# Another order of the last batches, a bank of their own for the last head means, and filler products

## The diff under test

The calls of the last batches are put in another order on TensorE, VectorE and ScalarE. VectorE's `far_rows` moves from before batch 7's first mask to after `scale_output(7)`, and TensorE's `far_inputs` and `near_inputs(6)` move behind `output_projection(7)`. `head_means` now runs the products of the denominators first and that of the squares last, for every batch; for batch 7 it writes bank F0 instead of bank C. `warm(n)` runs n products of 128 x 128 by 128 x 256 into bank F1, which nothing reads.

```diff
@@ -158,6 +158,9 @@
         def side(hh):
             return hh % 2 * HP + hh // 2
 
+        def means_bank(b):
+            return C if b < B - 1 else F0
+
         block = ctx.enter_context(nc.Block())
 
 
@@ -251,6 +254,10 @@
                                                 embT[:, c, b * IMG:(b + 1) * IMG], ident)
                 x.then_inc(sem["emb_ps"], 1)
 
+            def warm(n):
+                for _ in range(n):
+                    mm(ps[:, F1, 0:D], ident, wf2s[:, 0:D])
+
             def turn(o, src, done):
                 for t in range(2):
                     for k in range(KD):
@@ -418,15 +425,17 @@
                 x.then_inc(sem["ov_ps"], 1)
 
             def head_means(b):
-                pe.wait_ge(sem["sq"], b + 1)
-                mm(ps[:, C, 0:4 * R], const("headmean", P), flat(sq[:, :, :]), True, False)
+                bank = means_bank(b)
+                if b < B - 1:
+                    pe.wait_ge(sem["sq"], b + 1)
                 pe.wait_ge(sem["zzb"], b + 1)
                 for k in range(KD):
                     for t in range(2):
                         at = k * 2 * R + t * R
-                        x = mm(ps[:, C, at:at + R], ZZb[:, t, k * P:(k + 1) * P], const("ident")[:, 0:R], False,
-                               k == KD - 1 and t == 1)
-                x.then_inc(sem["ms_ps"], 1)
+                        mm(ps[:, bank, at:at + R], ZZb[:, t, k * P:(k + 1) * P], const("ident")[:, 0:R],
+                           k == 0 and t == 0, False)
+                pe.wait_ge(sem["sq"], b + 1)
+                mm(ps[:, bank, 0:4 * R], const("headmean", P), flat(sq[:, :, :]), False, True).then_inc(sem["ms_ps"], 1)
 
             def output_projection(b):
                 pe.wait_ge(sem["ogT"], b + 1)
@@ -573,28 +582,34 @@
                 logits(5)
                 qk_products(7, 1)
                 head_means(6)
+                slot_scores(7)
                 ranks(5)
-                slot_scores(7)
-                output_projection(6)
                 turn_u(7, 0)
                 turn_u(7, 1)
+                output_projection(6)
+                warm(1)
                 turn_QE(7, 0)
+                turn_QE(7, 1)
                 turn_h1(6)
-                turn_QE(7, 1)
+                warm(3)
+                slot_weights(7, 0)
+                slot_weights(7, 1)
                 logits(6)
-                slot_weights(7, 1)
-                slot_weights(7, 0)
-                ranks(6)
                 slot_weights(7, 2)
                 mix_values(7)
+                ranks(6)
+                head_means(7)
+                warm(2)
+                output_projection(7)
                 far_inputs()
+                turn_h1(7)
+                warm(1)
+                logits(7)
                 near_inputs(6)
-                head_means(7)
-                output_projection(7)
-                turn_h1(7)
-                logits(7)
                 ranks(7)
+                warm(4)
                 near_inputs(7)
+                warm(1)
 
             fill()
             for i in range(4, 8):
@@ -783,7 +798,7 @@
 
             def head_rms(b):
                 act.wait_ge(sem["ms_ps"], b + 1)
-                fn(flat(rms[:, :, :]), ps[:, C, 0:4 * R], ACT.Ln, sem["ms_ln"])
+                fn(flat(rms[:, :, :]), ps[:, means_bank(b), 0:4 * R], ACT.Ln, sem["ms_ln"])
                 act.wait_ge(sem["ms_ln"], b + 1)
                 fn(rms[:, :, :], rms[:, :, :], ACT.Exp, sem["rms"], scale=-0.5)
 
@@ -914,14 +929,14 @@
                 head_squares(6)
                 logit_exps(5)
                 head_rms(6)
-                rstd2(6)
                 numerators(7, 0)
                 numerators(7, 1)
+                rstd2(6)
+                keep_hT(6)
+                keep_cross(7)
+                logit_exps(6)
+                head_squares(7)
                 near_rows(6)
-                keep_hT(6)
-                logit_exps(6)
-                keep_cross(7)
-                head_squares(7)
                 head_rms(7)
                 keep_hT(7)
                 rstd2(7)
@@ -1277,28 +1292,28 @@
                 mask_A(6, 2, sem["d1_ps"], sem["a1"])
                 mask_P(7, 0)
                 gate_output(6)
+                mask_P(7, 1)
                 choose_expert(5)
-                mask_P(7, 1)
                 probability(5)
+                decay_scores(7, 0)
+                decay_scores(7, 1)
+                softmax_shift(7, 0)
+                scale_output(6)
+                softmax_shift(7, 1)
                 choose_slot(5)
-                decay_scores(7, 0)
-                scale_output(6)
-                decay_scores(7, 1)
                 residual(6)
-                softmax_shift(7, 0)
-                softmax_shift(7, 1)
+                scale_queries(7, 0)
+                scale_queries(7, 1)
+                denominators(7)
                 shift2(6)
-                scale_queries(7, 0)
-                denominators(7)
-                scale_queries(7, 1)
+                mask_A(7, 0, sem["d0_ps"], sem["a0"])
                 choose_expert(6)
-                probability(6)
-                far_rows()
-                mask_A(7, 0, sem["d0_ps"], sem["a0"])
-                choose_slot(6)
                 mask_A(7, 2, sem["d1_ps"], sem["a1"])
                 gate_output(7)
+                probability(6)
+                choose_slot(6)
                 scale_output(7)
+                far_rows()
                 residual(7)
                 shift2(7)
                 choose_expert(7)
```

## The computation

```python
h = concat([patches(x) @ W.T + b, txt], axis=1)          # 8 x 177 x 256
# attention on z = layernorm(h):
q, k, v = silu(z @ Wq), silu(z @ Wk), z @ Wv
f = log_sigmoid(z @ Wf1 @ Wf2); s = 1 - exp(f)           # 8 heads x 64 slots
hk = hk * exp(f) + k (x) s;  p = softmax(q . hk)         # token by token
hv = hv * exp(f) + s (x) v;  o = p . hv
o = rms_norm_per_head(o * sigmoid(z @ Wg1 @ Wg2)) * norm_w
h = h + o @ Wo
# experts on z = layernorm(h):
probs = softmax(z @ Wr); e = argmax(probs)
rank = earlier tokens that chose e;  keep = rank < 177
h[token] += probs[e] * (relu(z @ W1[e]) @ W2[e])         # kept tokens only
```

## Where the time went without the edit

| | |
|---|---|
| time before, median of 3 runs | 348.0 us (347.54 to 350.34) |
| the profiled execution's own time | 350.08 us |
| its span in the profile | 347.8 us |
| mean granted TensorE clock | 0.915 |
| busy: PE / VectorE / ScalarE / GpSimd | 87% / 52% / 42% / 37% |

### Its profile

How to read it: one execution, slowest core, us unless ns; L and a number is a source line. 1 busy time by engine, 2 the same in 40 slices (tenths; PEclk the granted TensorE clock), 3 DMA queues, 4 the chain that set the end, 5 groups by cost and what they waited for, 6 DMA issues and landing times.

```text
span 347.8 us, 7265 instructions
## 1 busy us (share of the span) xinstructions
PE 301.6 (87%) x3000; PEld 270.2 (78%) x3000; DVE 182.3 (52%) x433; ACT 147.7 (42%) x282; POOL 128.4 (37%) x100
## 2 busy tenths in 40 slices
PE   4884989989899999999998895698599999999991
PEld 2573878878788878887887784685489999999990
DVE  2524486786988979978969588430501111001111
ACT  1167185675756646747555443101222223322220
POOL 6006254252764675655707604150130220122222
PEclk9998599999999999999999899555569999999997
DMA  8999400000001010020010001100018875560001
GB/s 242 268 341 422 198 4 2 2 18 7 0 10 37 4 34 13 0 43 5 7 41 14 16 17 30 38 9 16 21 19 221 346 254 197 204 254 23 19 13 29
DMA packets 17706, 29.90 MB, mean 86 GB/s; under 512 B 7449, under 2 KB 13702, under 8 KB 15626
## 3 DMA queue, kind: packets, MB, share of 16 engines
q1 hardware_dynamic: 9858, 25.21, 22.0%
q0 software_dynamic: 7040, 2.92, 3.9%
q10 hardware_dynamic: 776, 1.30, 1.1%
HBM read 23.46 MB, written 5.98 MB: 85 GB/s over the span
## 4 chain that ended last, share of the span: by engine, by line
PE 57%; DVE 14%; ACT 7%; issue 7%; DMA 6%; POOL 3%; SPq 3%; POOLq 0%; DVEq 0%; ACTq 0%
PE ps L228 51%; ACT qsg L691 3%; DMA table<-rows,slot 3%; DVE uT L962 3%; DMA wrs<-in_wr 2%; DVE PAs L1055 2%; PE ps L257 2%; PE ps L320 1%; SPq L181 1%; ACT nl L691 1%; DVE rows L962 1%; DVE st L1076 1%; PE ps L657 1%; DVE PAs L962 1%; POOL sT L1380 1%
## 5 line engine op out<-in xcount | busy, mean ns | idle before, releaser
L1422 POOL DMA_INDIRECT table<-rows,slot x16 | 33.4, 2085 | 43.7 <-issue 40.3
L228 PE MATMUL ps<-gab,w1s 128*128 128x177 f32 x256 | 42.0, 324 | 1.2 <-ACT gab L691 0.6
L1479 POOL DMA_INDIRECT out<-eDx,ix x16 | 15.4, 965 | 74.0 <-DVE ix L1343 59.5
L228 PEld LDWEIGHTS ps<-gab,w1s 128*128 128x128 f32 x256 | 40.7, 197 | 1.8 <-issue 1.8
L1350 DVE SCALAR_TENSOR_TENSOR eDx<-ps,PAs 96x256 f32<-96x256 f32 (+1 forms) x16 | 7.0, 475 | 64.1 <-PE ps L657 64.1
L228 PE MATMUL ps<-ST,w2s 128*128 128x177 f32 x256 | 40.1, 314 | 0.0
L1380 POOL TENSOR_TENSOR sT<-cst,sf 128x712 f32<-128x712 f32 x8 | 16.4, 2048 | 60.6 <-ACT sf L691 60.6
L228 PEld LDWEIGHTS ps<-ST,w2s 128*128 128x128 f32 x256 | 38.6, 189 | 0.0
L228 PE MATMUL ps<-QET,ST 64*89 64x23 f32 (+2 forms) x640 | 29.5, 243 | 7.9 <-DVE PAs L1055 6.7
L228 PEld LDWEIGHTS ps<-QET,ST 64*89 64x89 f32 (+1 forms) x640 | 27.0, 161 | 11.8 <-DVE PAs L1055 7.9
L691 ACT ACTIVATE ST<-ps 128x354 f32<-128x354 f32 x32 | 14.9, 466 | 26.6 <-PE ps L228 26.6
(11 more groups left out here) (138 smaller groups left out, 621.0 us busy)
## 6 DMA issues: line engine op xcount, KB each, us to landing
w1s<-in_w SPq DMA_DIRECT2D x8, 1024.0 KB, 6.5
w2s<-in_w SPq DMA_DIRECT2D x8, 1024.0 KB, 7.1
table<-zero SPq DMA_DIRECT2D x1, 1560.0 KB, 13.1
PAs<-table SPq DMA_DIRECT2D x8, 195.0 KB, 4.4
w2s<-in_patches ACTq DMA_DIRECT2D x2, 441.0 KB, 8.8
w1s<-in_tok_w SPq DMA_DIRECT2D x2, 384.0 KB, 4.1
out<-rows SPq DMA_DIRECT2D x8, 89.0 KB
out<-rows SPq DMA_DIRECT2D x8, 88.0 KB
```

Of the source, the lines that this page charges most:

```text
L228: return nc.tensor.matmul(o, lhsT, rhs, start=start, stop=stop)
L1422: nc.gpsimd.indirect_dma_start(out=table, out_offset=bass.IndirectOffsetOnAxis(ap=slot[:, par, t:t + 1], axis=0), in_=rows[:, par, t, :], ...
L1479: nc.gpsimd.indirect_dma_start(out=out_rows, out_offset=bass.IndirectOffsetOnAxis(ap=ix[0:n, e, t:t + 1], axis=0), in_=yo[0:n, e % YB, t, ...
```

## On the chip

New time over old: 0.9695, so faster.

The kernel took 337.62 us in the median of five runs (336.24 to 340.22), beside 349.54 us before, also in five runs (the first three had given 348.0 us); the ratio is 0.9695, 95% interval 0.9653 to 0.9738, so 3.0% faster. The profiled execution took 340.22 us, with a span of 337.9 us (before: 350.08 and 347.8 us), at a mean granted clock of 0.95 (before 0.915); the four others were granted 0.957 to 0.965.

What follows compares the result with a forecast made beforehand. Bound: batch 7's chain of VectorE and ScalarE steps with short TensorE products, before the experts. Savings of 11.5 us, less 3 given back, plus 2.5 for the clock, net 11 us: 337.0 us forecast, range 332.5 to 341.0.

Steps and rivals of the forecast that it cites:

- The wait for the mask behind the far rows: Batch 7's first mask: TensorE idles while VectorE normalises late-arriving far rows first; moving them was to save 3.4 us.
- The far and one-hot products ahead of the head means: TensorE before batch 7's head means: products of far rows and batch 6 occupy it; moving them was to save 4.2 us.
- The denominators' products ahead of the squares: Batch 7's head means: eight denominator products ran after the squares; run before them in their own bank, 1.9 us saved.
- Softmax and weights of batch 7 about 2 us sooner: Batch 7's softmax and weights: earlier by an estimated 2 us, since routing of batches 5 and 6 steps back.
- Batch 5's slots 6 us later, the far rows at 231 us, 1 us lost: Batch 5's later slot choice delays its writes and the far rows, perhaps 1 us past need; within the 3 us deducted.
- 3 us given back by the products in their new place: Far products before batch 7's h1 turn, batch 6's before its ranks; 3 us deducted, including the late far rows.
- The clock, 2.5 us, no more: Half clock from about 217 to 257 us: fillers and fewer waits save 2.5 us, limited by expert 1's rows.
- The feared way out: Strongest way to no gain: far rows some 12 us later than reckoned, residual 7 behind them, 348.5 us.

Runs made afterwards that it cites:

- the far part alone: Kernel before with only far rows behind scale_output(7), far products behind the output projection and batch 6's one-hot products behind its logits, no fillers: 342.26 us, ratio 0.9800.

## Review

### Why the prediction was right

The forecast was 337.0 us, 11 us less than before, and 337.62 us were measured, 10.7 us less by the ratio. **The main cause of the gain is that the far rows left the chain of batch 7**: VectorE no longer waits for their transfer ahead of batch 7's first mask, and TensorE no longer runs their products and batch 6's one-hot products ahead of batch 7's head means. Moved alone in the old kernel, this took 342.3 us, 2.0% less (ratio 0.980, 0.974 to 0.986), 7.0 of the 10.7 us that the ratio of 0.9695 makes of 349.5; most of it was won while the granted clock was 0.50, as before. All the rest of the change without it took 347.3 us, ratio 0.997, 1.1 us. The rest cannot do much alone, since the wait for the far rows then holds batch 7's first mask until 24.1 us after its first P mask (22.7 before, 16.0 with the whole change), however soon the work ahead of it is done, and its fillers hold back the last one-hot products by some 2 us. (The P mask is VectorE's multiplication by maskP; times within batch 7 are counted from its start, in one profiled execution of each kernel, since executions reach it up to 4 us apart.) What is left of the whole, 2.6 us (10.7 - 7.0 - 1.1), is no more than the uncertainty of these three times, 1 to 2 us each. Counted from the P mask it is 4.0 us: the end comes 6.4 us sooner with the far part alone, 0.8 us with all the rest alone, 11.2 us with both. So by these traces the rest is worth 4.8 us once the far part has been moved. These come without the fillers too, where the end lies 133.3 us after the P mask (133.5 with them, 138.3 with the far part alone); how much is the order and how much the granted clock, no run separates.

The steps of the sum, one by one:

- *The wait for the mask behind the far rows, 3.4 us.* Right. With the far part alone the first mask started 3.1 us sooner (19.51 instead of 22.65 us after batch 7's first P mask).
- *The far and one-hot products ahead of the head means, 4.2 us.* Too large: with the far part alone the stretch from the gated to the scaled output shrank from 8.20 to 5.38 us, 2.8 us. The products lay partly in time in which TensorE waited for the squares anyway (those ended 1.07 us after the gated output began). The prediction had taken occupied time for time on the chain.
- *The denominators' products ahead of the squares, 1.9 us.* Not run alone. In the trace after, they start at 224.94 us and the squares' product at 226.31 us, 0.5 us after the squares were there, so most of their 1.58 us is off the chain.
- *Softmax and weights of batch 7 about 2 us sooner.* Too small: the first mask came 6.7 us sooner, and 3.1 of that is the wait, so 3.6 us. Part of it is the clock: the 48 products of the first and cross weights took 3.54 us before and 1.98 us after.
- *Batch 5's slots 6 us later, the far rows at 231 us, 1 us lost.* The times are right (the slots 6.4 us later, counted from the P mask; the far rows used at 231.13 us), and no loss was measured: with batch 5's slot choice alone put back to its early place the kernel took 337.5 us. It is not a clean measure, since batch 7's first mask then came 3.0 us later. In the trace after, VectorE waits 1.76 us for the far rows, and the residual starts 0.4 us after its products are done (231.38 us).
- *3 us given back by the products in their new place.* Did not come. From the scaled output to batch 7's slots are 8.53 us after (granted clock 1.00 from 230 us on) and 10.82 us before (0.50); with the far part alone (0.50 up to 235 us, then 0.84) they are 10.12 us. The far products lie beside the residual and cost little.
- *The clock, 2.5 us, no more, because TensorE soon waits for expert 1's rows.* The mechanism is seen, and the size was off. The granted clock is 1.00 from 217 to 225 us and from 230 to 250 us, 0.66 between, and expert 0 starts 15.2 us sooner (35.75 instead of 50.94 us after the P mask), not 11. Then TensorE idles 2.84 us for expert 1's rows, which come 14.8 us after the slots, and in the profiled execution the next layer runs at half clock for part of its 7.59 us. With expert 1's rows read from a blank table, which waits for no write, the kernel took 334.6 us (ratio 0.954, against 0.9695). But the trace of that run shows the gain in the hidden layer (5.05 us) and not in the wait: TensorE came to the turn of expert 1's inputs 48.6 us after the P mask, after at 48.5 us. What the wait alone costs is not shown.

So the mechanism is right, and the total is that close by luck: two errors cancel, too little gained up to expert 0 (11 us forecast, 15.2 in the profiled execution), and too little taken back behind it (4.0 us were lost from there to the end). The feared way out, far rows 12 us late, did not occur: batch 5's write took 9.12 us from its issue.

No gain of the filler products was measured in the kernel as it stands: without them it took 336.4 us (ratio 0.963, 0.958 to 0.968). In the profiled execution the granted clock is 1.00 from 230 to 240 us (0.56 without them) and expert 0 starts 2.9 us sooner; the idle 2.84 us ahead of expert 1 and the 2.5 us of its slower hidden layer then take back what was won. Whether they win something in executions without that slow layer is open: the kernel with the same fillers and batch 5's slots early, where expert 1's layer ran at full clock, ended 2.3 us sooner after the P mask than the one without fillers, yet it took 337.5 us in the median. With expert 1's rows from a blank table they are worth 1.6% (334.6 us with, 337.7 us without).

### What to carry to other kernels

When an engine with a fixed order does side work that waits for a transfer, try moving that work behind the last step of the main chain; until it was moved here, reordering ahead of it gained little (1.1 us, against 10.7 us together). A gain up to some point need not reach the end: 15.2 us at expert 0 were 11.2 us at the end, with a path of nearly fixed length (slots to the next expert's rows) in between. Measure that path before paying for a faster clock. Compare runs from a common point close ahead of the change, when executions differ on the way to it. Products that occupy an engine are not all on the chain: subtract the time in which it would have waited anyway.

### What the runs showed of the hardware

The path from batch 7's slot indices through GpSimd's indirect write into HBM and the read back to the first normalised row took nearly the same in all kernels that read those rows: 14.29 us before (250.00 to 264.29), 14.76 us after (237.36 to 252.12), 14.54 us without fillers (235.08 to 249.62), 14.32 us with batch 5's slots early (236.62 to 250.94), 14.09 us with the far part alone (241.17 to 255.26) and 14.03 us with it undone (249.50 to 263.53). TensorE's granted clock was 0.50 at the start of that path before (250 to 257 us) and 1.00 after (240 to 250 us). The largest piece is the indirect write of 89 rows of 1,040 bytes, 8.28 us after, from the start of GpSimd's instruction (which takes 2.04 us of it) to its landing; batch 5's took 10.68 us before and 9.12 us after. The Trainium skill's page "DMA: Bandwidth & Descriptors", in its section "Anatomy of one DMA — SWDGE (gpsimd) path", gives a fit of 2.0 us plus the bytes at 436 GB/s for a transfer from GpSimd, which for these 92,560 bytes would be an estimate of 2.2 us; the measured times are 3.8 times that and more.

An idle time of 2.84 us on TensorE was followed by half clock (0.55 from 255 to 260 us) in the profiled execution of the kernel after, and one of 2.40 us in the run with batch 5's slots early was not: there the next layer took 5.05 us. Which of the two comes is not settled by these runs; it is 2.5 us of difference between executions.
